# A two-layer graph attention stage: the node update spread over neighbouring passes, a table load of its own, another order of products, own rows added on VectorE

## The chip, the core and the metric

One Trainium2 chip, one core. The metric is the device time of one execution in microseconds (us); the table below has the median of three runs. The engines are TensorE (PE in the rows; PEld is its weight load), VectorE (DVE), ScalarE (ACT), GpSimd (POOL) and SyncE (SP). DMA queues are fed by SP and by GpSimd.

## What is computed

The whole program is a graph network over 100000 nodes with 128 features and 50000 edges that are sorted by destination. First come three attention layers, in which every node also has an edge to itself, and then an edge and node network, each with a residual and a layer norm. The part that the change touches is attention layers 1 and 2 on the edge slots and, run between their steps, the last node update of the nodes. Cut to what matters:

```
def gat_conv(x, src, dst, n, W, att_src, att_dst, bias, concat):
    xp = (x @ W).reshape(n, H, C)                       # H = 4, C = 32
    e = leaky_relu(a_src[src] + a_dst[dst], 0.2)        # edges and self loops
    ex = exp(e - segment_max(e)[dst]);  s = segment_sum(ex)
    return segment_sum(xp[src] * (ex / s[dst])) + bias
h = relu(gat_conv(x, ..., W1, ...));  h = relu(gat_conv(h, ..., W2, ...))
x = layernorm(x + gat_conv(h, ..., W3, ...))
agg = segment_max(relu([x[src], x[dst], w] @ W1 + b1) @ W2 + b2)
out = layernorm(x + relu([x, agg] @ U1 + c1) @ U2 + c2)
```

A node without an incoming edge has `agg` 0; its update needs no edge, and it is this update, `layernorm(x + relu(x @ U1a + c1) @ U2 + c2)`, that runs for groups of 512 nodes inside attention layers 1 and 2.

## The kernel before

`attend` is called once for each of the two layers. The edge slots stand as 392 columns of 128; a pass handles R = 8 columns (1024 slots), so a layer has 49 passes. In each pass two halves ("lanes" 0 and 1) of four columns go through PSUM. One pass also takes one group of 512 nodes through the node update.

Each engine runs its own instruction stream. A stream is written by a function `slot(j, k)` that lists the engine's steps, and each step is given with a lag: `at_lap(step, j, k, 2)` in slot k does the step for pass k-2. `laps` writes out nine slots, then a loop over slots, then three more slots (four for SP) to drain. Engines meet only at semaphores, and within an engine nothing overtakes. So a step's place in `slot` and its lag together set when it can run.

The steps, by engine, are these.

- SP: `inputs` loads the destination ids (`a_ids`, line 964) and the rows of the slots' own destination nodes (`a_dst`, line 971). `load_x1` loads the group for the node update (`a_y`, line 984) once `store_fin` of four passes before has landed. `store_fin` (line 991, lag 3) waits for `fin_done` of the `norm` step and stores the finished group. `store_rows` (line 977, lag 4) stores the pass's result rows. All of these stand in one queue in this order.
- GpSimd: eight indirect gathers per pass (line 946) of the source rows, once `msg_done` of four passes before has come.
- TensorE, edge part: `turn_in` transposes `a_dst` (layer 1 only), `project` multiplies it by W1, `turn_q` and `turn_peak` transpose the logits and their maxima, `denominators` and (layer 2) `spread_logits` are eight small products each with the mask `a_same`. `mix` (lines 1062 and 1063) makes for each column the sum of two products: messages times mask and own rows times mask. `multiply` takes the result by the next layer's weights. `project` and `multiply` share the one PSUM tile `a_pW`, and so each waits for the other's copy to SBUF.
- TensorE, node part: `turn_x1`, `times_u1` and `times_u2`.
- ScalarE copies each result from PSUM (`take_dT`, `take_projections`, `rectify`, `take_rows`, `take_x1`, `take_u`), does `exponentials` (Exp), `take_root` (Sqrt of the variance) and `norm` (line 1185), which ends the node update of a group. Exp and Sqrt each bring a table load when the other came before.
- VectorE: `logits`, `divide`, `peaks`, `build_same` (the mask, from `a_ids`; in layer 2 also a product with `a_dst`), `shift`, `weigh` (line 1289: one 128x1024 product for the messages and one for the own rows), and for the node part `residual` (line 1298, then moments) and `coefficients` (line 1306).

## Time and profile before

| | |
|---|---|
| median of 3 runs | 5697.44 us (5697.18 to 5703.08) |
| the profiled execution | 5700.36 us |
| its span, first to last instruction | 5698.6 us |
| busy share of PE, DVE, ACT, POOL | 77%, 58%, 47%, 55% |
| mean granted TensorE clock | 0.881 |
| DMA, mean | 159 GB/s |

The program is a row of stages, and the page's shares are means over all of them. The two stages that matter here lie between 1213 and 2288 us (layer 1, with its number of rows and seam) and between some 2290 and 3204 us (layer 2). How long a pass takes in them is read from the timeline, what they wait for from the waits view inside such a stretch.

### The profile page before, as it was taken

How to read it: one execution, taken by the hardware profiler on the slowest of the kernel's cores; microseconds unless marked ns; L12 is line 12 of the kernel's file. 1: busy time of each engine (PE TensorE's matmuls, PEld its weight loads, DVE VectorE, ACT ScalarE, POOL GpSimd, SP SyncE). 2: the span in 40 equal slices, each digit the busy share in tenths (PEclk: the TensorE clock that was granted, in tenths of full speed). 3: DMA queues.
4: the chain of work that ended last, by engine and by line, in shares of the span. 5: the costliest groups of instructions: out<-in, count | busy, mean ns of one | idle time of the engine just before them, and what ended most of it. 6: DMA issues, size and time to landing. Idle time of an engine off the chain costs nothing. (4 is left out here: it accounts for less than half of the span.)

```text
span 5698.6 us, 106568 instructions
## 1 busy us (share of the span) xinstructions
PE 4392.6 (77%) x29107; PEld 3754.2 (66%) x29392; DVE 3278.5 (58%) x12098; ACT 2684.9 (47%) x5352; POOL 3109.7 (55%) x3164
## 2 busy tenths in 40 slices
PE   4689999948777777488888455554999979888886
PEld 3588899947777776477777443333999965444443
DVE  4356666634444443455555477777777756555654
ACT  2356666625555554245554354442666643333332
POOL 1467777763333331444444276642666647777776
PEclk9799999968888888588888777786999989999998
DMA  7999977734444443355565387772656643323331
GB/s 105 180 289 316 306 226 227 223 114 134 122 130 133 128 127 99 107 166 160 162 170 158 93 242 222 219 212 82 192 185 189 185 130 104 95 92 95 95 96 61
DMA packets 871008, 907.96 MB, mean 159 GB/s; under 512 B 193677, under 2 KB 601301, under 8 KB 870720
## 3 DMA queue, kind: packets, MB, share of 16 engines
q1 hardware_dynamic: 681776, 746.88, 43.6%
q0 software_dynamic: 88576, 156.29, 10.5%
q10 hardware_dynamic: 100368, 1.61, 1.6%
q8 instruction: 101, 1.65, 0.1%
q14 instruction: 187, 1.53, 0.1%
HBM read 482.26 MB, written 430.59 MB: 160 GB/s over the span
## 5 line engine op out<-in xcount | busy, mean ns | idle before, releaser
L946 POOL DMA_INDIRECT a_src<-table,k_src_i x392 | 372.8, 951 | 611.5 <-DVEq L1292 503.9
L1882 POOL TENSOR_TENSOR c_z<-c_sd,c_al 128x512 f32<-128x512 f32 x392 | 437.7, 1149 | 358.6 <-DVEq L1980 176.9
L946 POOL DMA_INDIRECT a_src<-table,k_gsrc_t_i x392 | 373.3, 952 | 435.1 <-DVEq L1292 325.1
L606 POOL DMA_INDIRECT d_xd<-in_x,k_dst_i x392 | 373.0, 952 | 319.2 <-issue 128.9
L1549 POOL DMA_INDIRECT w_src<-table,k_gsrc_i x392 | 374.8, 956 | 192.0 <-issue 101.5
L2152 POOL DMA_INDIRECT out_rows<-e_fin,k_first_i x392 | 387.3, 988 | 125.2 <-issue 118.8
L611 POOL DMA_INDIRECT table<-k_slot,k_mapped_i x392 | 383.0, 977 | 126.8 <-issue 126.8
L2145 POOL DMA_INDIRECT e_src<-table,k_gsrc_i x392 | 384.2, 980 | 119.5 <-issue 118.3
L1904 PE MATMUL c_pm<-k_W,c_zT 128*128 128x128 f32 x3136 | 413.7, 275 | 0.0
L1904 PEld LDWEIGHTS c_pm<-k_W,c_zT 128*128 128x128 f32 x3136 | 380.8, 192 | 0.0
L1942 ACT ACTIVATE c_zT<-c_pz 128x512 f32<-128x512 f32 x392 | 233.7, 596 | 268.9 <-PE c_pz L1895 268.9
L1052 PE MATMUL a_pd<-a_w,a_same 128*128 128x4 f32 x1568 | 239.2, 285 | 147.1 <-ACT a_w L1143 147.1
L1052 PEld LDWEIGHTS a_pd<-a_w,a_same 128*128 128x128 f32 x1568 | 230.8, 233 | 164.1 <-ACT a_w L1143 164.1
L1062 PE MATMUL a_pX<-a_same,a_msg 128*128 128x128 f32 x1568 | 320.7, 288 | 0.0
L1063 PE MATMUL a_pX<-a_same,a_own 128*128 128x128 f32 x1568 | 313.8, 283 | 0.0
L1895 PE MATMUL c_pz<-k_ident,c_z 128*128 128x128 f32 x1568 | 236.8, 274 | 49.5 <-POOL c_z L1882 35.7
L1306 DVE RECIPROCAL a_rstd<-a_rstd 128x4 f32<-128x4 f32 x98 | 17.4, 178 | 426.5 <-ACT a_rstd L1179 426.5
L1298 DVE TENSOR_TENSOR a_y<-a_pY,a_y 128x512 f32<-128x512 f32 x98 | 67.8, 692 | 333.5 <-PE a_pY L1096 333.3
L1062 PEld LDWEIGHTS a_pX<-a_same,a_msg 128*128 128x128 f32 x1568 | 259.0, 207 | 0.0
L1063 PEld LDWEIGHTS a_pX<-a_same,a_own 128*128 128x128 f32 x1568 | 251.7, 202 | 0.0
L768 ACT ACTIVATE d_r<-d_p 128x544 f32<-128x544 f32 x196 | 119.3, 624 | 266.2 <-SPq L650 208.4
L501 DVE TENSOR_SCALAR d_x<-d_y,d_aggr,d_rstd 128x128 f32<-128x128 f32 x784 | 225.4, 368 | 16.6
(455 smaller groups left out, 12280.9 us busy)
## 6 DMA issues: line engine op xcount, KB each, us to landing
table<-d_r SPq DMA_DIRECT2D x196, 288.0 KB
table<-a_r SPq DMA_DIRECT2D x98, 576.0 KB, 4.1
table<-d_r SPq DMA_DIRECT2D x196, 272.0 KB
d_xin<-in_x SPq DMA_DIRECT2D x196, 256.0 KB
table<-d_x SPq DMA_DIRECT2D x196, 256.0 KB
a_ids<-edge_dst_row SPq DMA_DIRECT2D x98, 512.0 KB, 6.0
w_own<-table SPq DMA_DIRECT2D x98, 288.0 KB
a_dst<-table SPq DMA_DIRECT2D x49, 544.0 KB
```

The lines of the kernel that those rows point to most:

```text
L606: g.indirect_dma_start(xd[i][:, t, :], None, A["x"][:, :], bass.IndirectOffsetOnAxis(ap=K["dst_i"][:, n * MG + t:n * MG + t + 1], axis=0)) ...
L611: g.indirect_dma_start(T["t1_flat"][:, :], bass.IndirectOffsetOnAxis(ap=K["mapped_i"][:, col:col + 1], axis=0), K["slot"][:, col:col + 1], ...
L946: g.indirect_dma_start(S[i][:, t, :], None, rows[:, :], bass.IndirectOffsetOnAxis(ap=idx[:, col:col + 1], axis=0)).then_inc(arrived[i], 16)
L1052: ins = nc.tensor.matmul(pd[:, t * H:(t + 1) * H], same[i][:, t, :], w[c][:, 0, :, t], start=True, stop=True)
L1062: nc.tensor.matmul(pX[b][:, t * P:(t + 1) * P], msg[c][:, at_t, :], same[i][:, at_t, :], start=True, stop=False)
L1063: ins = nc.tensor.matmul(pX[b][:, t * P:(t + 1) * P], own[c][:, at_t, :], same[i][:, at_t, :], start=False, stop=True)
L1549: g.indirect_dma_start(S[i][:, t, :], None, T[3][:, :], bass.IndirectOffsetOnAxis(ap=K["gsrc3_i"][:, col:col + 1], axis=0)).then_inc(arriv ...
L1882: nc.gpsimd.tensor_tensor(z[b][t][:, :, :], sd[i][:, t, :].unsqueeze(1).to_broadcast([P, H, P]), al[b][:, t, :].unsqueeze(2).to_broadcast( ...
L1895: ins = nc.tensor.transpose(pz[t][:, h * P:(h + 1) * P], z[b][t][:, h, :], K["ident"][:, :])
L1904: ins = nc.tensor.matmul(pm[b][:, t * P:(t + 1) * P], zT[b][t][:, h * P:(h + 1) * P], K["W3"][:, h * P:(h + 1) * P], start=(h == 0), stop= ...
L2145: g.indirect_dma_start(S[n % RING][:, t, :], None, T[4][:, :], bass.IndirectOffsetOnAxis(ap=K["gsrc_i"][:, col:col + 1], axis=0)).then_inc ...
L2152: g.indirect_dma_start(out[:, :], bass.IndirectOffsetOnAxis(ap=K["first_i"][:, col:col + 1], axis=0), fin[n % RING][:, t, :], None, bounds ...
```

## The change

Four things change, all in `attend`.

1. The node update's steps move. On VectorE `residual` goes from the head of the slot to behind `shift`, and `coefficients` gets lag 2 in place of 1. On ScalarE `take_u` comes first and with lag 1, `take_root` follows `rectify` of lane 0 with lag 2, and `norm` gets lag 3 in place of 2 and stands ahead of `take_rows` of lane 1. On TensorE `times_u2` gets lag 1 and stands behind `mix` of lane 0, `turn_x1` stands behind `multiply` of lane 0, and `times_u1` ends the slot.
2. A step `ready_exp` is added: an Exp of one element per partition right behind the Sqrt, which brings the Exp table load to that place.
3. The products of TensorE come in a new order.
4. `own` is one buffer in place of two. VectorE adds it to `msg` after a drain (one 128x1024 add), and `mix` does one product per column.

SP's and GpSimd's streams are the same as before, row for row.

```diff
-        msg, own = ([sb(f"{s}{c}", [P, R, P]) for c in two] for s in ("msg", "own"))
+        warm = sb("warm", [P, 1])
+        msg, own = [sb(f"msg{c}", [P, R, P]) for c in two], sb("own", [P, R, P])
...
-                        nc.tensor.matmul(pX[b][:, t * P:(t + 1) * P], msg[c][:, at_t, :], same[i][:, at_t, :], start=True, stop=False)
-                        ins = nc.tensor.matmul(pX[b][:, t * P:(t + 1) * P], own[c][:, at_t, :], same[i][:, at_t, :], start=False, stop=True)
+                        ins = nc.tensor.matmul(pX[b][:, t * P:(t + 1) * P], msg[c][:, at_t, :], same[i][:, at_t, :], start=True, stop=True)
...
+                def ready_exp(n, k, j):
+
+                    nc.scalar.activation(warm[:, :], K["eps"][:, :], ACT.Exp)
+
...
                     for u in groups:
-                        at_lap(lambda n, k, j: take_root(n, k, j, u), j, k, 1)
+                        at_lap(lambda n, k, j: norm(n, k, j, u), j, k, 3)
                     at_lap(lambda n, k, j: take_rows(n, k, j, 1), j, k, 3)
-                    for u in groups:
-                        at_lap(lambda n, k, j: norm(n, k, j, u), j, k, 2)
...
+                    v.drain()
+                    nc.vector.tensor_tensor(msg[c][:, :, :], msg[c][:, :, :], own[:, :, :], ALU.add)
                     v.drain().then_inc(msg_done, 1)
...
                 def slot(j, k):
-                    for u in groups:
-                        at_lap(lambda n, k, j: residual(n, k, j, u), j, k, 1)
                     at_lap(logits, j, k, 1)
                     at_lap(divide, j, k, 2)
                     at_lap(peaks, j, k, 1)
                     at_lap(build_same, j, k)
                     at_lap(shift, j, k, 1)
+                    for u in groups:
+                        at_lap(lambda n, k, j: residual(n, k, j, u), j, k, 1)
                     at_lap(weigh, j, k, 2)
                     for u in groups:
-                        at_lap(lambda n, k, j: coefficients(n, k, j, u), j, k, 1)
+                        at_lap(lambda n, k, j: coefficients(n, k, j, u), j, k, 2)
```

ScalarE, layer 1, end of one slot and start of the next, before: `take_projections` of lane 1, Sqrt, `take_rows` of lane 1 and `norm`, which is of pass k-2.

```order
L1138 ACTIVATE a_dproj<-a_pW 128x544 [waits a1_projected,a1_msg_done]
L1179 ACT_TABLE_LOAD
L1179 ACTIVATE a_rstd<-a_aggr,k_eps_col 128x4 [waits a1_var]
L1162 ACTIVATE a_r<-a_pW 128x4x136 [waits a1_rows_done]
L1185 ACTIVATE a_y<-a_y,a_rstd 128x128 [waits a1_coefs]
L1185 ACTIVATE a_y<-a_y,a_rstd 128x128 x3
L1147 ACTIVATE k_num<-a_pX 128x4x2 [waits a1_mixed]
L1152 ACTIVATE a_hT<-a_pX,k_b_col 128x512 [waits a1_rows_done]
L1131 ACTIVATE a_dT<-a_pT 128x512 [waits a1_turned_d]
L1170 ACTIVATE a_xT<-a_pY 128x512 [waits a1_turned_x]
```

The same place after; line 1191 is `norm`, now of pass k-3, line 1185 is `ready_exp`, line 1133 `take_dT`.

```order
L1140 ACTIVATE a_dproj<-a_pW 128x544 [waits a1_projected,a1_msg_done]
L1191 ACTIVATE a_y<-a_y,a_rstd 128x128 [waits a1_coefs]
L1191 ACTIVATE a_y<-a_y,a_rstd 128x128 x3
L1164 ACTIVATE a_r<-a_pW 128x4x136 [waits a1_rows_done]
L1176 ACTIVATE a_uT<-a_pY,k_c_col 128x512 [waits a1_upd]
L1149 ACTIVATE k_num<-a_pX 128x4x2 [waits a1_mixed]
L1154 ACTIVATE a_hT<-a_pX,k_b_col 128x512 [waits a1_rows_done]
L1181 ACT_TABLE_LOAD
L1181 ACTIVATE a_rstd<-a_aggr,k_eps_col 128x4 [waits a1_var]
L1185 ACT_TABLE_LOAD
L1185 ACTIVATE a_warm<-k_eps_col 128x1
L1133 ACTIVATE a_dT<-a_pT 128x512 [waits a1_turned_d]
```

Both table loads now stand between `rectify` and `take_dT` of lane 0, and `norm` belongs to a pass one older.

SP, layer 1, one slot's turn, which is the same row for row in both kernels (but for the line numbers): the store of the finished group, the store of the rows, then the next slot's three loads.

```order
L991 DMA out_rows<-a_y 128x512 [waits a1_fin_done]
L977 DMA table<-a_r 128x8x144 [waits a1_took_r]
L964 DMA a_ids<-edge_dst_row 128x1024 [waits a1_built]
L971 DMA a_dst<-slot_x 128x8x128 [waits a1_turned_d]
L984 DMA a_y<-table 128x512 [waits a1_fin_stored30]
```

Nothing moves here. In slot k the first row waits for `norm` of pass k-3, and the third and fourth rows are the loads of pass k+1.

TensorE, layer 1, after, from `times_u2` (line 1096) on: `turn_q` (1043), `turn_in` (1018), `mix` (1063), `turn_peak` (1047), `project` (1028), `multiply` (1075).

```order
L1096 MATMUL a_pY<-k_U,a_uT 128x128 x4
L1043 MATMUL a_pq<-k_ident,a_q 128x128 [waits a1_q_done]
L1018 MATMUL a_pT<-k_ident,a_dst 128x128 [waits a1_took_dT,a1_d_in0]
L1018 MATMUL a_pT<-k_ident,a_dst 128x128 x3
L1063 MATMUL a_pX<-a_same,a_msg 128x128 [waits a1_took_h,a1_msg_done]
L1063 MATMUL a_pX<-a_same,a_msg 128x128 x3
L1047 MATMUL a_pq<-k_ident,a_peak 128x128 [waits a1_peaked]
L1028 MATMUL a_pW<-k_W1A,a_dT 128x136 [waits a1_took_r,a1_took_dT]
L1028 MATMUL a_pW<-k_W1A,a_dT 128x136 x3
L1018 MATMUL a_pT<-k_ident,a_dst 128x128 [waits a1_took_dT,a1_d_in0]
L1018 MATMUL a_pT<-k_ident,a_dst 128x128 x3
L482 MATMUL a_pW<-k_wide_parts,k_ones 128x272 [waits a1_took_p,a1_took_h]
```

Before, `turn_in` of lane 0 came right behind `mix` of lane 0, and `turn_x1`, `turn_q`, `project` followed; now `mix` of lane 1 and `turn_peak` stand between `turn_in` and `project`.

## Rows read from the trace of the kernel before

**Rows 1.** Windows, one stretch in layer 1, one in layer 2.

```profile
core 0: us, PE busy (x) PEld busy (x) DVE busy (x) ACT busy (x) POOL busy (x), PEclk, DMA share, GB/s
...
1600.00:1800.00 200.00, 160.60 (x1018) 147.97 (x1027) 84.31 (x272) 102.21 (x190) 73.25 (x78) 0.80 0.45 127
...
2600.00:2800.00 200.00, 167.74 (x1118) 156.92 (x1131) 107.82 (x352) 98.76 (x209) 90.79 (x96) 0.86 0.56 160
```

**Rows 2.** Timeline, DVE: first and last `residual` of layer 1, then of layer 2.

```profile
start us, us, engine line op out<-in xcount [idle before <-releaser]
1226.86 0.69 DVE L1298 TENSOR_TENSOR a_y<-a_pY,a_y 128x512 f32<-128x512 f32 x1 [8.66 <-PE a_pY L1096]
...
2241.23 0.69 DVE L1298 TENSOR_TENSOR a_y<-a_pY,a_y 128x512 f32<-128x512 f32 x1 [2.61 <-PE a_pY L1096]
...
2350.47 0.69 DVE L1298 TENSOR_TENSOR a_y<-a_pY,a_y 128x512 f32<-128x512 f32 x1 [9.99 <-PE a_pY L1096]
...
3168.30 0.69 DVE L1298 TENSOR_TENSOR a_y<-a_pY,a_y 128x512 f32<-128x512 f32 x1 [2.96 <-PE a_pY L1096]
```

**Rows 3.** Waits from 1600 to 1700 us: total, times, longest.

```profile
DVE a_rstd L1306 <- ACT a_rstd L1179: 37.2, 5, 8.8
...
SPq L990 <- ACT a_y L1185: 86.7, 5, 18.7
```

**Rows 4.** Timeline of a pass in layer 1, ACT and SP queue.

```profile
1626.46 1.64 ACT L1185 ACTIVATE a_y<-a_y,a_rstd 128x128 f32<-128x128 f32 x4
...
1632.94 0.62 ACT L1138 ACTIVATE a_dproj<-a_pW 128x544 f32<-128x544 f32 x1 [1.72 <-PE a_pW L1027]
...
1628.26 0.35 SPq L991 DMA_DIRECT2D out_rows<-a_y  x1
1628.98 0.41 SPq L977 DMA_DIRECT2D table<-a_r  x1
1630.08 0.35 SPq L964 DMA_DIRECT2D a_ids<-edge_dst_row  x1
1630.79 0.49 SPq L971 DMA_DIRECT2D a_dst<-slot_x  x1
1631.62 0.55 SPq L984 DMA_DIRECT2D a_y<-table  x1
```

**Rows 5.** DMA view, 1628 to 1640 us; last, 2800 to 2900: us to landing.

```profile
a_dst<-slot_x SPq DMA_DIRECT2D x1, 512.0 KB, 6.5
...
a_y<-table SPq DMA_DIRECT2D x6, 256.0 KB, 7.7
```

**Rows 6.** Timeline, PE, layer 1; the last at half clock.

```profile
1608.18 0.60 PE L1017 MATMUL a_pT<-k_ident,a_dst 128*128 128x128 f32 x4
...
1610.61 1.19 PE L1027 MATMUL a_pW<-k_W1A,a_dT 128*128 128x136 f32 x8
...
1614.83 0.40 PE L482 MATMUL a_pW<-k_wide_parts,k_ones 128*128 128x272 bf16 x2
1615.06 1.09 PE L1075 MATMUL a_pW<-k_W2A,a_hT 128*128 128x136 f32 x8
...
1620.46 2.16 PE L1027 MATMUL a_pW<-k_W1A,a_dT 128*128 128x136 f32 x8
```

**Rows 7.** Windows of PE alone after idle time: busy, granted clock, DMA share, GB/s.

```profile
1232.00:1233.00 1.00, 0.93 (x4) 0.50 0.28 72
...
1237.00:1238.00 1.00, 0.14 (x1) 0.58 0.64 194
```

**Rows 8.** Timeline of layer 2: `spread_logits`, and first of eight gathers.

```profile
2803.19 1.85 PE L1037 MATMUL a_pL<-a_ml,a_same 128*128 128x8 f32 x16
...
2806.30 0.94 POOL L946 DMA_INDIRECT a_src<-table,k_gsrc_t_i  x1 [8.32 <-DVEq L1292]
```

**Rows 9.** Page, part 5: own rows' product; timeline, DVE: the 128x1024 operation.

```profile
L1063 PE MATMUL a_pX<-a_same,a_own 128*128 128x128 f32 x1568 | 313.8, 283 | 0.0
...
1637.37 1.22 DVE L1289 TENSOR_TENSOR a_own<-a_dproj,a_al 128x1024 f32<-128x1024 f32 x1
```

More of the change, by code:

```diff
@@ L1101, in slot @@
                     at_lap(lambda n, k, j: mix(n, k, j, 0), j, k, 3)
+                    for u in groups:
+                        at_lap(lambda n, k, j: times_u2(n, k, j, u), j, k, 1)
+                    at_lap(turn_q, j, k, 1)
                     if first:
                         at_lap(lambda n, k, j: turn_in(n, k, j, 0), j, k)
-                    for u in groups:
-                        at_lap(lambda n, k, j: turn_x1(n, k, j, u), j, k)
-                    at_lap(turn_q, j, k, 1)
+                    at_lap(lambda n, k, j: mix(n, k, j, 1), j, k, 3)
+                    at_lap(turn_peak, j, k, 1)
                     if first:
                         at_lap(lambda n, k, j: project(n, k, j, 0), j, k)
-                    at_lap(lambda n, k, j: mix(n, k, j, 1), j, k, 3)
-                    if first:
                         at_lap(lambda n, k, j: turn_in(n, k, j, 1), j, k)
-                    at_lap(turn_peak, j, k, 1)
-                    for u in groups:
-                        at_lap(lambda n, k, j: times_u1(n, k, j, u), j, k)
                     at_lap(lambda n, k, j: multiply(n, k, j, 0), j, k, 3)
@@ L1117, in slot @@
                         at_lap(spread_logits, j, k)
-                    at_lap(denominators, j, k, 1)
+                    for u in groups:
+                        at_lap(lambda n, k, j: turn_x1(n, k, j, u), j, k)
                     if first:
                         at_lap(lambda n, k, j: project(n, k, j, 1), j, k)
-                    at_lap(lambda n, k, j: multiply(n, k, j, 1), j, k, 3)
+                        at_lap(denominators, j, k, 1)
+                        at_lap(lambda n, k, j: multiply(n, k, j, 1), j, k, 3)
+                    else:
+                        at_lap(lambda n, k, j: multiply(n, k, j, 1), j, k, 3)
+                        at_lap(denominators, j, k, 1)
                     for u in groups:
-                        at_lap(lambda n, k, j: times_u2(n, k, j, u), j, k)
+                        at_lap(lambda n, k, j: times_u1(n, k, j, u), j, k)
                 laps(pe, slot, 3)
@@ L1189, in slot @@
                 def slot(j, k):
+                    for u in groups:
+                        at_lap(lambda n, k, j: take_u(n, k, j, u), j, k, 1)
                     at_lap(lambda n, k, j: rectify(n, k, j, 0), j, k, 3)
+                    for u in groups:
+                        at_lap(lambda n, k, j: take_root(n, k, j, u), j, k, 2)
+                    if groups:
+                        at_lap(ready_exp, j, k, 1)
                     if first:
                         at_lap(lambda n, k, j: take_dT(n, k, j, 0), j, k)
+                    at_lap(lambda n, k, j: rectify(n, k, j, 1), j, k, 3)
+                    if first:
+                        at_lap(lambda n, k, j: take_projections(n, k, j, 0), j, k)
+                        at_lap(lambda n, k, j: take_dT(n, k, j, 1), j, k)
+                    at_lap(exponentials, j, k, 1)
+                    at_lap(lambda n, k, j: take_rows(n, k, j, 0), j, k, 3)
                     for u in groups:
@@ L1195, in slot @@
                     if first:
-                        at_lap(lambda n, k, j: take_projections(n, k, j, 0), j, k)
-                    at_lap(lambda n, k, j: rectify(n, k, j, 1), j, k, 3)
-                    if first:
-                        at_lap(lambda n, k, j: take_dT(n, k, j, 1), j, k)
-                    for u in groups:
-                        at_lap(lambda n, k, j: take_u(n, k, j, u), j, k)
-                    at_lap(lambda n, k, j: take_rows(n, k, j, 0), j, k, 3)
-                    at_lap(exponentials, j, k, 1)
-                    if first:
                         at_lap(lambda n, k, j: take_projections(n, k, j, 1), j, k)
                     for u in groups:
-                        at_lap(lambda n, k, j: take_root(n, k, j, u), j, k, 1)
+                        at_lap(lambda n, k, j: norm(n, k, j, u), j, k, 3)
                     at_lap(lambda n, k, j: take_rows(n, k, j, 1), j, k, 3)
-                    for u in groups:
-                        at_lap(lambda n, k, j: norm(n, k, j, u), j, k, 2)
                 laps(act, slot, 3)
@@ L1287, in weigh @@
                     mine = dp[i] if first else D[i]
-                    for rows, k_of, z in ((S[i], 0, msg[c]), (mine, 1, own[c])):
+                    for rows, k_of, z in ((S[i], 0, msg[c]), (mine, 1, own)):
                         nc.vector.tensor_tensor(z[:, :, :].rearrange("p t (h c) -> p t h c", h=H),
```

2 lines of the change are left out of this document (1 added, 1 removed).

## The prediction, as it was put on record

> **What bounds the kernel now.** I read the windows first, to see whether any engine is full in the two stages. None is: in layer 1 PE is busy 160.6 of 200 us at a mean granted clock of 0.80, VectorE 84, ScalarE 102, and the DMA engines carry 0.45 of what they can; in layer 2 it is 167.7, 107.8, 98.8 and 0.56 [rows 1]. So a pass is as long as a chain of waits. Its length comes from the timeline: 48 passes from 1226.86 to 2241.23 us are 21.13 us each in layer 1, and 48 from 2350.47 to 3168.30 us are 17.04 us in layer 2 [rows 2]. The waits view names the chain: VectorE waits up to 8.8 us for the Sqrt, 37.2 us in five passes [rows 3], and everything that VectorE has to do in the next slot (logits, peaks, exponentials, denominators, the projection of lane 1, then Sqrt again) is queued behind that. The change cuts this chain: with lag 2 for `take_root`, `coefficients` and with lag 1 for `times_u2`, no step of the node update waits for one of the same slot in a row.
>
> The last thing to read is what has slack now. SP waits for `norm` 86.7 us in those five passes [rows 3]. It then issues in a row the store of the group, the store of the rows and the three loads [rows 4]. Since `norm` has lag 2 before, the loads behind it are those for the pass after next, so they have over a whole pass to land. That slack is what the change spends, and I follow it below.
>
> **The change part by part.**
>
> *Own rows added by VectorE.* PE loses 16 of the product instructions per pass. They hold 313.8 us of busy time in 98 passes [rows 9], overlapped, so 3.2 us a pass is the upper bound; two lanes at a clock of 2.4 GHz take it for less. VectorE gets one more 128x1024 operation at 1.22 us [rows 9], with a drain. A pass of layer 2 has 107.8 / 11.7 = 9.2 us of VectorE work [rows 1]; with 1.2 us more and some 2.5 us of drains and issue it stays under 13.5 us. Neither matters as long as the pass is longer, and I put both at nothing on the path. If the cover were gone, 1.3 us a pass would be due.
>
> *Table loads.* Two per pass before and two after. They now stand between `rectify` and `take_dT` of lane 0. They cost the path nothing if `take_dT` waits for something later than they end, which is so below.
>
> *Node update in steps one pass apart.* This removes the chain of the Sqrt. It would leave each layer to its engines: in layer 1 the products and the copies through `a_pW` in turn, about 14.4 us, in layer 2 VectorE at about 13.1 us. That would be the result if loads were free.
>
> *What comes last instead: `norm` with lag 3.* SP's queue is the same row for row. In slot k it stops at the store of pass k-3, which waits for `norm` of pass k-3, and behind it stand the loads of pass k+1. Before, that `norm` ran in slot k-1; now it runs near the end of slot k. The loads of pass k+1 are then issued at the very end of slot k, and slot k+1 wants `a_dst` almost at once, ahead of its own `norm`. That closes a loop: `norm`, store and loads, transposes of `a_dst`, ..., `norm`. Its length is the new pass.
>
> The DMA part of the loop: `norm` ends at 1626.46 + 1.64 = 1628.10; the load of `a_dst` is issued at 1630.79 [rows 4] and lands 6.5 us later [rows 5], which is 9.2 us after `norm`. In that trace GpSimd had just ended its gathers. After the change `msg_done` comes about 2 us ahead of `norm` in layer 1 and 2 us behind it in layer 2, so the eight gathers (1.25 us apart, some 10 us from their first [rows 8]) lie in the same time as the loads. In layer 2, where they half do so now, `a_y` takes 7.7 us [rows 5], so it lands 3.5 + 7.7 = 11.2 us after `norm`, and `a_dst` stands one place ahead of it. The bounds are 9.2 and 11.2 us. I take 10.2, as `a_dst` is ahead of `a_y` in the same queue.
>
> Why the middle can be too low stands in the Trainium skill, "DMA: Bandwidth & Descriptors", section "Queues, rings and completion order": an engine takes turns between the queue rows that have work. By that the gathers get all they ask for while they last, the load would be near the upper bound, and both layers 1 us a pass longer. The widening of the layer 2 landing in [rows 5] speaks for it, its small size against it.
>
> The rest of the loop in layer 1, at full clock [rows 4, 6]: `turn_in` 0.6; `mix` of lane 1 and `turn_peak`, which now stand between it and `project` (priced as another eight product instructions, 0.9, and 0.1; `take_dT` hides in them) 1.0; `project` 1.2; copy 0.7 with its latencies; bias and `multiply` 1.3 (1614.83 to 1616.15); copy 0.7; `project` of lane 1 1.3; half a microsecond of its copy until `norm` can follow; `norm` 1.64; gaps 0.2. The sum is 9.1, and the loop 19.3 us.
>
> But the clock will not be full. PE has after `norm` only the last `multiply`, `times_u1`, `mix`, `times_u2` and `turn_q` to do, about 4 us, and then stands idle for 6 us until `a_dst` is there. After an idle time the trace shows PE at work from 1232.07 on at a granted 0.50 (1.2 GHz), and full clock only from 1237.9 on, 5.8 us later [rows 7]. `project` takes 2.16 us at half clock against 1.19 [rows 6]. So `turn_in`, `mix` and `project` of lane 0 run at half: 0.4 + 1.0 + 1.0 = 2.4 us more. Loop: 19.3 + 2.4 = 21.7 us, where 21.13 us stood. The bounds are 18.3 (landing 9.2, full clock) and 23.9 (landing 11.2, and bias and `multiply` at half too, 1.2 more).
>
> Layer 2 has no `turn_in`; its `build_same` takes `a_dst` at the end. From landing: product with `a_dst` and drain 0.35; `spread_logits` 1.85 [rows 8]; `turn_x1` 0.6 [rows 6]; copy 0.6 [rows 4]; `norm` 1.64 [rows 4]; gaps 0.3; the sum is 5.35. Landing as above 10.3 (544 KB). Loop: 15.65 us, where 17.04 us stood. PE is idle there about 2.6 us ahead of `spread_logits`; with half clock in it the loop would be some 2 us longer. Bounds: 14.5 and 18.3 (landing 11.2).
>
> *Sum.* Layer 1: 49 x (21.7 - 21.13) = +28 us. Layer 2: 49 x (15.65 - 17.04) = -68 us. Other stages, filling and draining: nothing. Together -40 us. The profiled execution took 5700.4 us with a span of 5698.6; it would be 5660. The median of the runs lies 2.9 us under it, so the forecast is 5657 us.
>
> **The rivals.**
>
> *The loads are hidden after all* (the slots slide against each other so that SP is passed early). Then the engines bound: 14.4 and 13.1 us a pass, 49 x (6.7 + 3.9) = 520 us less, 5180 us. Against it: SP's order leaves no freedom, and the first row of its turn waits for a `norm` that stands behind this slot's work on `a_dst`. Chance 0.06.
>
> *The clock stays full in layer 1*, because the busy spell before the idle time carries over or the idle time is shorter than I think. Layer 1 takes 19.3 us a pass, 118 us less than forecast: 5539 us. For it: in layer 2 the low spells are short already, mean clock 0.86 [rows 1]. Chance 0.20.
>
> *Slower: the clock stays at half through the whole loop.* The mechanism is the gap in PE while it waits for `a_dst`, the place is `multiply` of lane 0 in layer 1 and `spread_logits` with `turn_x1` in layer 2. Layer 1 comes to 22.9 us (+59 us to the forecast) and layer 2 to 17.0 us (+66): 5782 us. With layer 1 alone it is 5716 us. It decides from a loop in layer 1 that is 1.4 us over the 21.13 of today, while layer 2 wins what I forecast. The Trainium skill, "TensorE: Matmul & The Clock Gate", section "What's actually happening", speaks for this: throttled is the default state and activity is what releases it. So a change that lines up PE's idle time in one gap is punished where the next work is the critical one. In [rows 7] the trace agrees. Chance 0.22, a third of it beyond 5750 us.
>
> *My forecast*, 0.52, with a range of its own from 5600 to 5705 us: a landing 0.7 us off in either layer makes 34 us.
>
> **How the numbers follow.** A measurement of this kernel can tell 0.2% from no change, 11 us, so the borders are 5686 and 5709 us. Faster: 0.06 + 0.20 + 0.40 of my own case, 0.66. Within: 0.10 of my case and 0.03 of the slower rival, 0.13. Slower: 0.19 of that rival and 0.02 of mine, 0.21. The range goes from 5530, which takes in the rival with the full clock, to 5750 us; what is left out is the hidden loads, the far part of the slower rival and a few hundredths.
>
> **What would show it.** In the profile after: the wait of VectorE for the Sqrt is gone. The longest wait of PE in layer 1 is at `turn_in`, released by the DMA of `a_dst`, and it is 5 to 7 us in each pass; if it is not there, the loop is not the bound and the first rival holds. The granted clock is 0.5 in the windows from that wait to `project`. SP issues the load of `a_dst` within 3 us of `norm` and its transposes follow 9 to 11 us after `norm`. In layer 2 the mask product waits for `a_dst` or `a_ids`, and `spread_logits` follows it at once. Passes are 21.7 and 15.7 us long. VectorE's `weigh` has three operations of 1.2 us and nobody waits for the third. If layer 1 is shorter with the wait at `turn_in` in place, the price of the clock or of the landing was wrong; if layer 2 is not shorter by a microsecond or more, the landing was.

## The result, and the profile after

The changed kernel takes 5683.3 us (median of 16 runs, 5666.5 to 5705.6), the kernel before on the same chip 5703.1 us (16 runs, 5693.4 to 5711.2). The ratio is 0.9968, 95% interval 0.9957 to 0.9979: the change is worth some 18 us, and the medians lie 19.8 us apart. The forecast was 40 us faster, a ratio of 0.993.

The page first. PE has 16 product instructions less in each pass and VectorE one operation more. No engine is full.

```profile
span 5681.4 us, 104061 instructions
...
PE 4289.1 (75%) x27824; PEld 3601.6 (63%) x27824; DVE 3394.8 (60%) x12196; ACT 2694.1 (47%) x5450; POOL 3130.7 (55%) x3164
...
L1018 PE MATMUL a_pT<-k_ident,a_dst 128*128 128x128 f32 x392 | 91.0, 377 | 371.2 <-DMA a_dst<-slot_x 371.2
```

The last row is the new limit in one line: over layer 1 PE stands idle for 371.2 us in front of its transposes of `a_dst`, released by the DMA. The windows and the waits of the stretches that [rows 1] and [rows 3] show of before:

```profile
core 0: us, PE busy (x) PEld busy (x) DVE busy (x) ACT busy (x) POOL busy (x), PEclk, DMA share, GB/s
1600.00:1800.00 200.00, 130.05 (x855) 117.08 (x854) 94.04 (x273) 100.75 (x192) 71.08 (x72) 0.81 0.45 123
2600.00:2800.00 200.00, 174.14 (x995) 156.75 (x995) 128.45 (x373) 103.66 (x231) 95.39 (x97) 0.76 0.59 170
```

```profile
engine line waited for: us in total, times, longest us
...
PE a_pT L1018 <- DMA a_dst<-slot_x: 28.9, 4, 8.4
...
DVE a_same L1228 <- DMA a_ids<-edge_dst_row: 14.9, 4, 5.0
```

The wait of VectorE for the Sqrt, 37.2 us in [rows 3], is gone, and waits for loads stand in its place. In layer 2 the clock fell from 0.86 to 0.76.

The loop can be followed row by row in layer 1's timeline. ScalarE and SP's queue, then PE (columns as in [rows 2]; the first two rows are ScalarE, the second a table load that is already done when PE gets its data):

```profile
1630.14 1.64 ACT L1191 ACTIVATE a_y<-a_y,a_rstd 128x128 f32<-128x128 f32 x4
...
1638.35 1.28 ACT L1185 ACT_TABLE_LOAD   x1
```

```profile
1631.93 0.36 SPq L992 DMA_DIRECT2D out_rows<-a_y  x1
1632.66 0.41 SPq L978 DMA_DIRECT2D table<-a_r  x1
1633.77 0.35 SPq L965 DMA_DIRECT2D a_ids<-edge_dst_row  x1
1634.47 0.41 SPq L972 DMA_DIRECT2D a_dst<-slot_x  x1
```

```profile
1636.82 0.27 PE L1043 MATMUL a_pq<-k_ident,a_q 128*128 128x128 f32 x1
1642.92 1.11 PE L1018 MATMUL a_pT<-k_ident,a_dst 128*128 128x128 f32 x4 [5.83 <-DMA a_dst<-slot_x]
1643.82 1.91 PE L1063 MATMUL a_pX<-a_same,a_msg 128*128 128x128 f32 x8
...
1645.74 2.02 PE L1028 MATMUL a_pW<-k_W1A,a_dT 128*128 128x136 f32 x8
...
1648.78 1.09 PE L1075 MATMUL a_pW<-k_W2A,a_hT 128*128 128x136 f32 x8
```

`norm` ends at 1631.78, `a_dst` is issued at 1634.47 and its transposes begin at 1642.92, 11.1 us after `norm`. Over the 39 passes between 1350 and 2200 us that distance is 10.0 to 12.0 us, mean 11.0, and PE's idle time in front of the transposes is 4.8 to 8.4 us, mean 7.0. Then PE works at half clock (2.02 us for `project`, which takes 1.19 at full clock) until about 1648.5, and at full clock after that. The granted clock says the same:

```profile
core 0: us, PE busy (x), PEclk, DMA share, GB/s
1642.00:1648.00 6.00, 5.08 (x24) 0.50 0.15 48
1649.00:1655.00 6.00, 5.66 (x48) 1.00 0.05 12
```

The load itself got slower. It took 6.5 us to land in [rows 5] and takes 8.3 us here, with GpSimd's eight gathers, 1.25 us apart, beside it (`--dma` view of 1628 to 1640 us, then the timeline's first gather):

```profile
a_dst<-slot_x SPq DMA_DIRECT2D x1, 512.0 KB, 8.3
```

```profile
1631.23 0.94 POOL L947 DMA_INDIRECT a_src<-table,k_src_i  x1 [13.52 <-DVEq L1301]
```

In layer 2 VectorE is what waits for the loads: for `a_dst` in 31 and for the ids in 24 of the passes between 2350 and 3133 us. In the rest neither load is waited for.

```profile
DVE a_ml L1233 <- DMA a_dst<-table: 34.0, 31, 1.9
DVE a_same L1228 <- DMA a_ids<-edge_dst_row: 32.0, 24, 2.7
```

A pass of layer 2 whose load is late looks like this. The product behind the wait takes 3.40 us, the denominators 3.41, each nearly twice what it takes at full clock:

```profile
2689.19 3.40 PE L1038 MATMUL a_pL<-a_ml,a_same 128*128 128x8 f32 x16 [2.66 <-DVEq L1235]
...
2695.14 3.41 PE L1053 MATMUL a_pd<-a_w,a_same 128*128 128x4 f32 x16
```

**Where the time went.** The spans of the stages in us, before and after, each from one issue of a queue to a later one that both traces have:

| stage | before | after | difference |
|---|---|---|---|
| up to layer 1 | 1212.5 | 1211.9 | -0.6 |
| layer 1, with its seam | 1075.9 | 1073.8 | -2.1 |
| layer 2, with its seam | 915.7 | 877.4 | -38.3 |
| weighing the edges, with the seam | 728.0 | 726.4 | -1.6 |
| combine (first `c_own` to first `e_src`) | 721.8 | 746.6 | +24.8 |
| messages | 1044.7 | 1045.3 | +0.6 |

(The whole span goes from 5698.6 to 5681.4 us, -17.2.) The two layers win 40.4 us together. The combine stage, whose code was not touched, gives 24.8 of it back. ("Combine" is a later step of the program; `first c_own` is its first load of own rows and `first e_src` the first gather of the stage behind it.) Its two ends in the trace of after (the columns are minimum, median and maximum ns of one, then first and last start in us):

```profile
L1859 SPq DMA_DIRECT2D c_own<-table x98: 405/405/741, 3889.5 to 4586.5; - x98
...
L2154 POOL DMA_INDIRECT e_src<-table,k_gsrc_i x392: 941/961/1092, 4636.1 to 5620.6; - x196
```

And in the trace of before, the same issues:

```profile
L1850 SPq DMA_DIRECT2D c_own<-table x98: 405/405/737, 3932.1 to 4604.0; - x98
```

```profile
L2145 POOL DMA_INDIRECT e_src<-table,k_gsrc_i x392: 943/978/1078, 4653.9 to 5638.0; - x196
```

### The profile page after: what moved, and what is told of

It is laid out like the page before. It is cut to its first block and busy times, and to the rows that moved or that the text cites. A ratio compares the mean times of both kernels' runs of the same rounds, so it can differ in the third digit from the quotient of the medians.

```text
span 5681.4 us, 104061 instructions
## 1 busy us (share of the span) xinstructions
PE 4289.1 (75%) x27824; PEld 3601.6 (63%) x27824; DVE 3394.8 (60%) x12196; ACT 2694.1 (47%) x5450; POOL 3130.7 (55%) x3164
## 3 DMA queue, kind: packets, MB, share of 16 engines
q0 software_dynamic: 88576, 156.29, 10.5%
## 5 line engine op out<-in xcount | busy, mean ns | idle before, releaser
L947 POOL DMA_INDIRECT a_src<-table,k_gsrc_t_i x392 | 388.4, 991 | 389.7 <-DVEq L1301 279.5
L1018 PE MATMUL a_pT<-k_ident,a_dst 128*128 128x128 f32 x392 | 91.0, 377 | 371.2 <-DMA a_dst<-slot_x 371.2
L1018 PEld LDWEIGHTS a_pT<-k_ident,a_dst 128*128 128x128 f32 x392 | 65.8, 195 | 381.9 <-issue 289.3
L1063 PE MATMUL a_pX<-a_same,a_msg 128*128 128x128 f32 x1568 | 273.6, 333 | 9.0 <-DVEq L1301 9.0
L1228 DVE TENSOR_TENSOR a_same<-a_ids,k_dst_col 128x1024 f32<-128x1024 f32 x98 | 120.1, 1225 | 203.2 <-DMA a_ids<-edge_dst_row 194.3
L794 DVE COPY d_r<-d_p 128x32 f32<-128x32 f32 x196 | 37.5, 191 | 331.2 <-PE d_p L736 329.1
L501 DVE TENSOR_SCALAR d_x<-d_y,d_aggr,d_rstd 128x128 f32<-128x128 f32 x784 | 224.8, 368 | 16.6
L475 PE MATMUL w_po<-k_parts,k_ones 128*128 128x512 bf16 x98 | 47.0, 479 | 235.7 <-ACT w_uT L1653 235.7
```

The lines of the kernel that those rows point to most:

```text
L947: g.indirect_dma_start(S[i][:, t, :], None, rows[:, :], bass.IndirectOffsetOnAxis(ap=idx[:, col:col + 1], axis=0)).then_inc(arrived[i], 16)
L1063: ins = nc.tensor.matmul(pX[b][:, t * P:(t + 1) * P], msg[c][:, at_t, :], same[i][:, at_t, :], start=True, stop=True)
```

## The experiments

Two questions. Is the pass in both layers bound by the loop `norm`, SP's queue, landing, PE at half clock, as predicted? And what is it in the combine stage that costs 25 us? "Pace" is the distance of `residual` from pass to pass, in the middle 32 passes unless the mean over all 48 intervals is named. It is 21.8 us in layer 1 and 16.6 in layer 2 in the changed kernel, 21.3 and 17.0 in the kernel before.

**Early loads.** The store that waits for `norm` is put one pass later, and ahead of the group's load `load_x1`. So the edge loads of pass k+1 no longer stand behind the `norm` that runs in slot k, but behind the one of the slot before.

```diff
                     at_lap(inputs, j, k)
+                        at_lap(lambda n, k, j: store_fin(n, k, j, u), j, k, 4)
                         at_lap(lambda n, k, j: load_x1(n, k, j, u), j, k)
-                        at_lap(lambda n, k, j: store_fin(n, k, j, u), j, k, 3)
                     at_lap(store_rows, j, k, 4)
```

> The changed kernel, with SP's order alone altered: the store of the finished group gets lag 4 and stands ahead of the group's load, so that the ids and the own destination rows of pass k+1 are issued behind norm of pass k-4, one slot earlier. Load theory (the loop norm, loads, transposes of a_dst, norm bounds both layers): PE's wait for a_dst (5.8 us a pass in layer 1) vanishes, layer 1 falls from 21.75 to 14.5 to 16 us a pass and layer 2 from 16.3 to 13.2 to 14.5, so 5683 - 49 x 6.5 - 49 x 2.5 = about 5240 us (5180 to 5330). Clock theory (the half clock alone is what costs, the loads are only a symptom): at most 2.4 us a pass less in layer 1, nothing in layer 2, 5565 us. VectorE theory (the added 128x1024 operation bounds layer 2): layer 2 stays at 16.3.

5276.2 us, ratio 0.9249 (0.9233 to 0.9264). Pace 15.2 and 14.0 us, both inside what was expected. In 1600 to 1700 us no wait for `a_dst` or `a_ids` is left, and the clock in layer 1 is nearly full (columns as above):

```profile
1600.00:1800.00 200.00, 167.70 (x1249) 149.08 (x1249) 138.30 (x403) 144.82 (x282) 105.40 (x108) 0.96 0.65 180
```

So the wait in SP's queue is shown as what held both layers up, in layer 1 in every pass from the third or fourth on and in layer 2 in those whose loads were late. In layer 1 PE then waits for ScalarE's copy of the first transposed rows, which stands behind the two table loads:

```profile
1700.23 1.19 PE L1028 MATMUL a_pW<-k_W1A,a_dT 128*128 128x136 f32 x8 [1.93 <-ACT a_dT L1133]
```

**Filled gap.** The changed kernel and its loop, but in layer 1 PE gets 24 products that feed nothing, to do while `a_dst` is on its way.

```diff
-                    pe.wait_ge(d_in[i], turns(j, k, held) * 16 + 16)
                     if later(n, 1) or b > 0:
                         pe.wait_ge(took_dT, n * 2 + b)
+                    if b == 0:
+                        for t in range(24):
+                            nc.tensor.matmul(pT[:, 0:P], K["ident"][:, :], K["ident"][:, :], start=True, stop=True)
+                    pe.wait_ge(d_in[i], turns(j, k, held) * 16 + 16)
```

> The changed kernel with 24 dummy products (128x128, into the bank that turn_in is about to write) in layer 1 ahead of the wait for a_dst, so that PE is busy in the gap. Some 5.3 us of work at full clock for a gap of 5.8 us. Load theory with the clock priced as on record: turn_in, mix and project of lane 0 run at full clock, 1.7 to 2.4 us less a pass, layer 1 from 21.75 to 19.4 to 20.0, 5683 - 49 x 2 = 5585 us. If the clock is no part of the loop: 21.75 stays, or rises by up to 1 us a pass where the dummies end after the landing (5683 to 5730 us).

5636.2 us, ratio 0.9874 (0.9829 to 0.9918). Layer 1 does what was expected: its pace is 19.8 us, and its stage takes 991.2 us, 82.6 less than in the changed kernel. More work made the pass two microseconds shorter. The window:

```profile
1600.00:1800.00 200.00, 177.15 (x1411) 163.67 (x1410) 103.53 (x300) 110.41 (x210) 78.21 (x82) 0.97 0.48 139
```

The clock is 0.97, against 0.81 in the changed kernel. The total missed its expectation by 51 us, and 20 of these are again in the combine stage, 766.7 us here (more on it below).

**Own rows on PE again.** The rest of the change stays.

```diff
-                        ins = nc.tensor.matmul(pX[b][...], msg[c][...], same[i][...], start=True, stop=True)
+                        nc.tensor.matmul(pX[b][...], msg[c][...], same[i][...], start=True, stop=False)
+                        ins = nc.tensor.matmul(pX[b][...], own[c][...], same[i][...], start=False, stop=True)
...
-                    v.drain()
-                    nc.vector.tensor_tensor(msg[c][:, :, :], msg[c][:, :, :], own[:, :, :], ALU.add)
```

> The changed kernel with part 4 undone: own rows as a second product on PE, no add on VectorE. Load theory: mix of lane 1 stands between turn_in and project in the loop of layer 1 and runs at half clock there, so its second half of products adds 0.9 to 1.8 us a pass, 44 to 88 us; in layer 2 mix is not in the loop from the landing to norm, so nothing, or up to 0.5 us less since VectorE has 1.3 us less to do. About 5740 us (5710 to 5770). VectorE theory for layer 2: layer 2 gets 1.3 us a pass shorter, 64 us less, which cancels the rise in layer 1: 5683 us.

5740.5 us, ratio 1.0061 (1.0044 to 1.0078), as expected. Against the changed kernel layer 1 is 50.0 us longer (pace 23.0), which fits the eight more products that stand in its loop at half clock. Layer 2 is 13.6 us longer, where nothing or a little less was expected; why stays open. Combine is 16.2 us shorter, 730.4. (The part ahead of layer 1, the same in both, took 7.6 us more in this trace.)

**The kernel before with its loads late.** Its code, with SP stopping one slot earlier at the stores.

```diff
-                        at_lap(lambda n, k, j: store_fin(n, k, j, u), j, k, 3)
-                    at_lap(store_rows, j, k, 4)
+                        at_lap(lambda n, k, j: store_fin(n, k, j, u), j, k, 2)
+                    at_lap(store_rows, j, k, 3)
```

> The kernel before, with SP's two stores at lags 2 and 3 in place of 3 and 4, which puts the loads of pass k+1 behind norm of pass k-2, at the end of slot k, as late against their use as in the changed kernel; nothing else. Load theory: in layer 1 a pass becomes landing (9.2 to 11.1 us after norm) plus the way from turn_in to norm in the kernel before (1629.18 to 1649.74, 20.6 us): 30 to 31.5 us against 21.1; in layer 2 the ids and a_dst land some 2 to 4 us after they are wanted: 19 to 21 against 17.04. Together 5700 + 49 x 9.5 + 49 x 3 = 6310 us (6200 to 6450). If the lateness of loads is no cost by itself: 5700 us.

6533.5 us, one run. Layer 1 has a pace of 30.7 us (30.2 over all passes), as expected. Layer 2 has 25.5 (25.0) where 19 to 21 were expected, and the total lies above the 6200 to 6450 us of the expectation. I had followed `a_dst` there, but in the kernel before `turn_x1` stands early in PE's slot, so it is `a_y` that PE waits for, and nearly all of the slot lies behind it:

```profile
PE a_pY L1085 <- DMA a_y<-table: 19.8, 3, 8.9
```

That suggests what the new order of products is for: with the node update cut apart, `turn_x1` has to stand late. No run has the changed kernel with the old order, so what the order is worth by itself is not shown.

**Without the placed table load.** The load for the exponentials comes where the first exponential asks for it.

```diff
-                    if groups:
-                        at_lap(ready_exp, j, k, 1)
```

> The changed kernel without the table load of the exponentials placed in the gap: the load happens where the first exponential asks for it, between the copies of the transposed sums and the exponentials. My theory for layer 1: in the middle of the stage the pass is bound by the way from the norm's copy through the SP queue to the landed rows and then through TensorE, ScalarE and VectorE; a table load of 1.28 us put back on this way, of which the row copies hid some part before, costs 0.5 to 1.3 us a pass: pace 21.8 goes to 22.3 to 23.1, the total to 5705 to 5745 (48 passes, 20 to 60 us), with layer 2 unchanged within 0.3 us a pass. Rival (the placed load only fills a place in which ScalarE would have been loading anyway, since the first exponential waits for TensorE and VectorE): pace 21.6 to 21.9, total 5675 to 5695.

5717.7 us, ratio 1.0014 (1.0001 to 1.0026). Pace 22.4 in layer 1; from its first to its last `residual` it takes 1039.8 us against 1012.1. In layer 2 the pace falls a little, from 16.6 to 16.2 us, 0.1 us more than the 0.3 that the expectation left it. The load is now in the loop, between the copy of lane 1's sums and the `norm` that everything waits for:

```profile
1641.14 0.59 ACT L1133 ACTIVATE a_dT<-a_pT 128x512 f32<-128x512 f32 x1
1641.75 1.28 ACT L1145 ACT_TABLE_LOAD   x1
1643.04 0.26 ACT L1145 ACTIVATE a_w<-a_dd 128x64 f32<-128x64 f32 x1
...
1645.68 1.63 ACT L1191 ACTIVATE a_y<-a_y,a_rstd 128x128 f32<-128x128 f32 x4
```

**The changed kernel once more**, and then with **PE's stream padded** to its old length, for the combine stage.

```diff
+                if not first:
+                    for t in range(208):
+                        nc.tensor.matmul(pq[:, 0:P], K["ident"][:, :], K["ident"][:, :], start=True, stop=True)
```

> The changed kernel once more, unaltered, for the stage that the change does not touch: the combine stage (first own row c_own to first edge source e_src) took 721.8 us in the kernel before and 746.6 after, 750.1 with the early loads, 766.7 with the filled gap, 730.4 and 731.6 where TensorE's stream is as long as before's. Theory A (the stage's time is a property of the program: how long an engine's stream of instructions is up to the stage's loop): it comes again at 744 to 749, total 5675 to 5695. Rival B (it is a property of the single run): anywhere from 720 to 767, with no relation to the 746.6.

> The changed kernel with 208 products that feed nothing, written out behind layer 2's last pass on TensorE, so that TensorE's stream again has as many instructions as before's up to the combine stage. Their results are overwritten and not read. By themselves they cost some 15 to 50 us at the end of each attention layer's last pass, so the total says nothing and the combine stage alone is read. Theory A (the stage depends on where in its stream TensorE's loop lies): the combine stage goes back to 720 to 733. Rival B (the stage depends on something else that the change moved, as VectorE's longer stream or the state in which the chip comes out of layer 2): it stays at 743 to 750.

5697.0 and 5752.1 us, one run each. Combine takes 746.8 us the second time (746.6 the first), so it is the program and not the run. With 208 products put in, as many as the change took out of PE's stream, it takes 750.8 (the expectation further down has it as 751.5), so the shorter PE stream is not the cause. My first idea fell, and what was left to compare was VectorE. The built programs of the four kernels with the own rows on PE have 5298 VectorE instructions each, and those with VectorE's addition in both layers 5350. The 52 more are 26 written-out passes in the two layers with an addition and a drain each. The combine loop lies behind them. VectorE's rows at a turn of that loop, about every 100 us, before:

```profile
4221.92 0.17 DVE L1978 COPY c_al<-k_alpha 128x16 f32 x1 [3.18 <-issue]
...
4321.12 0.18 DVE L1978 COPY c_al<-k_alpha 128x16 f32 x1 [3.40 <-issue]
```

and after:

```profile
4184.64 0.17 DVE L1987 COPY c_al<-k_alpha 128x16 f32 x1 [3.18 <-issue]
...
4187.69 0.17 DVE L1988 COPY c_joined<-k_joined 128x4 f32 x1 [2.88 <-issue]
...
4288.26 0.17 DVE L1987 COPY c_al<-k_alpha 128x16 f32 x1 [3.31 <-issue]
...
4291.14 0.17 DVE L1988 COPY c_joined<-k_joined 128x4 f32 x1 [2.70 <-issue]
```

Before, there is one stall a turn, of some 3.2 us, in which VectorE waits for nothing that the profile shows. After the change there is a second one right behind it. PE has such a stall at a turn of its own in both kernels. Before, it stands idle for that one alone (2.67 us at 4229.43). After:

```profile
4191.06 0.89 PE L1924 MATMUL c_pd<-k_ident,c_own 128*128 128x128 f32 x4 [2.02 <-DVEq L2009]
...
4195.37 1.11 PE L1904 MATMUL c_pz<-k_ident,c_z 128*128 128x128 f32 x4 [3.41 <-issue]
```

PE stands idle twice there, the first time for VectorE, and goes on at half clock (1.11 us where it took 0.65). From one `c_al` to the next the turn takes 103.6 us where it took 99.2, and five turns make 22 of the 25 us.

**VectorE's stream made longer**, in a kernel whose combine stage was short (early loads, own rows on PE, below) by 52 instructions, and in the changed kernel by 204, which is 256 more than before has. The addition is 26 or 102 times

```diff
+                        nc.vector.tensor_copy(rden[:, 0, 0:1], K["eps"][:, :])
+                        v.drain()
```

behind layer 2's last pass. Each has one run.

> Early loads with the own rows on TensorE (5239.7 us, combine stage 724.2 us), and behind layer 2's last pass 26 copies of one element with a drain each on VectorE: 52 instructions, as many as the changed kernel has more than the kernel before on VectorE. The combine stage is read, from the first c_own to the first e_src. So far it took 721.8, 724.2, 730.4 and 731.6 us in the four kernels whose VectorE stream has 5298 instructions, and 745.0, 746.6, 746.8, 750.1, 751.5 and 766.7 in the six runs of kernels with 5350; padding TensorE's stream did not move it. Theory A (the stall at the turn of the combine loop depends on where in VectorE's stream the loop lies): 743 to 752, with a second stall of 2 to 3 us at the copy of c_joined at every turn. Rival B (it is the own rows' buffer or the additions in the attention layers themselves, by memory place or by state): it stays at 720 to 732, one stall of 3.2 us a turn, at c_al.

> The changed kernel with 102 copies of one element with a drain each behind layer 2's last pass on VectorE: 5554 instructions, 256 more than the kernel before has and 204 more than the changed kernel. Theory A in a sharper form (instructions reach the engine in blocks of a power of two of at most 256 instructions, and what matters is where the loop lies in a block): the combine stage goes from 746.6 back to 720 to 733. If only the length matters and not in blocks: any value, 720 to 770. Rival B (not the position): 743 to 750. The copies themselves cost some 10 to 25 us at layer 2's end, so the total is not read.

The first takes combine from 724.2 to 753.2 us, a microsecond past the expected 743 to 752, the second from 746.6 back to 730.9. Neither edit touches the combine stage or a pass of a layer. The stalls follow. With 52 instructions more:

```profile
3806.57 0.17 DVE L1990 COPY c_al<-k_alpha 128x16 f32 x1 [3.24 <-issue]
...
3809.49 0.17 DVE L1991 COPY c_joined<-k_joined 128x4 f32 x1 [2.75 <-issue]
```

With 256 more than before, one a turn:

```profile
4259.41 0.17 DVE L1991 COPY c_al<-k_alpha 128x16 f32 x1 [3.21 <-issue]
...
4358.61 0.18 DVE L1991 COPY c_al<-k_alpha 128x16 f32 x1 [3.20 <-issue]
```

So 25 us hang on where in VectorE's stream the combine loop lies. That more instructions can also take the stall away, as the second run shows, speaks for a place within some block and not for a length; how large such a block is, and what stalls the engine, stays open (5324 instructions, below, have one stall as well).

VectorE's stream is not the only one. The 20 us that the filled gap's combine stage takes on top go with a second stall at PE's own turn, one product behind the first. Its PE stream is longer by 24 products in each written-out pass of layer 1:

```profile
4127.29 0.47 PE L1907 MATMUL c_pz<-k_ident,c_z 128*128 128x128 f32 x1 [3.85 <-issue]
4130.51 0.90 PE L1907 MATMUL c_pz<-k_ident,c_z 128*128 128x128 f32 x3 [2.75 <-issue]
```

The same pair stands at all five turns of that trace, and at none of the changed kernel's. It is read from the rows; no run moved it.

The totals of the two runs, 5310.8 and 5747.8 us, are of a chip on which the kernel before took 5756.0. In the traces taken there, the part ahead of layer 1 is 42 to 54 us longer than in those of the kernels that they are compared with.

**Early loads and own rows on PE**, both edits from above.

> The early loads (edge loads of the next pass put ahead of the row loads and of the stores in SP's stream, 5276 us) together with the own rows added by TensorE again instead of VectorE. Without the queue of SP in the pass, layer 1 is bound by ScalarE's way (pace 15.1) and layer 2 by VectorE and TensorE in turn (14.0), TensorE at half clock. Theory: the own product is 16 more small products on TensorE, 1.8 us at half clock, against one 1.2 to 1.3 us addition of VectorE taken away: layer 1 +0 to +0.9 us a pass, layer 2 +0 to +0.8, total 5276 to 5350. Rival (VectorE alone bounds both layers there, so that taking its addition away is a gain): layer 2 pace 12.8 to 13.8, total 5210 to 5270.

5239.7 us, ratio 0.9176 (0.9154 to 0.9198). The rival had it right for layer 2, and more than right: its mean pace is 12.6 us (12.8 to 13.8 expected) against 14.1 with the addition on VectorE. Layer 1 goes the other way, 15.9 against 15.0. In layer 2 with early loads alone `mix` waits for the addition in most passes, 8.0 us in twelve of the fourteen of this window. Behind such a wait of 0.64 us its eight products took 2.07 us, where those of the other lane took 1.06. Without the addition that wait is gone and the clock is up. Window 2200 to 2400 us, here and then with early loads alone:

```profile
2200.00:2400.00 200.00, 197.05 (x1546) 184.19 (x1543) 149.91 (x476) 136.39 (x304) 137.69 (x128) 0.96 0.78 223
```

```profile
2200.00:2400.00 200.00, 180.69 (x1146) 161.03 (x1147) 149.97 (x439) 119.80 (x268) 109.68 (x114) 0.84 0.68 198
```

**Each layer its own way**: early loads, the addition on VectorE in layer 1, on PE in layer 2. And the same with ScalarE's first copy ahead of the two table loads.

```diff
+                        nc.tensor.matmul(..., msg[c][...], same[i][...], start=True, stop=first)
+                        if not first:
+                            nc.tensor.matmul(..., own[c][...], same[i][...], start=False, stop=True)
...
+                    if first:
+                        v.drain()
+                        nc.vector.tensor_tensor(msg[c][:, :, :], msg[c][:, :, :], own[c][:, :, :], ALU.add)
```

> Early loads, own rows added by VectorE in layer 1 and by TensorE in layer 2, each where it was shorter: layer 1's stage took 778 us with VectorE's addition and 830 with TensorE's; layer 2's 769 and 698. Theory (the two layers do not depend on each other): 778 + 698, the total 5239.7 - 52 = 5188 plus 0 to 25 in the combine stage, since VectorE's stream has 5324 instructions now: 5185 to 5215. Rival (the gain of TensorE's addition in layer 2 came from the clock that layer 1 left behind): layer 2 at 735 to 770, total 5225 to 5285.

> The same, and in layer 1 ScalarE copies the first transposed sums ahead of the two table loads (Sqrt, exponential) instead of behind them. With early loads TensorE waits 11.6 us in six passes for that copy. Theory: the pass of layer 1 gets 0.3 to 1.3 us shorter, 15.1 to 13.8 to 14.8, total 15 to 60 us below the kernel beside it. Rival (the loads then stand ahead of rectify of lane 1, for which lane 1's product waits just as much): within 10 us of it, or 10 to 30 slower.

The first has a ratio of 0.9125 (0.9108 to 0.9143) to the kernel before, the best of all: 5250.4 us where before takes 5756.0. On the chip of the earlier runs (5705.6) that ratio makes 5206 us, inside the 5185 to 5215 expected. From first to last `residual` the layers take 712.0 us (717.9 with early loads alone) and 609.7 (604.7 in the kernel with PE's), so each keeps its gain beside the other. Combine, with 5324 VectorE instructions, is at 731.4. The second is 29 us slower, ratio 0.9174 (0.9145 to 0.9203), with a mean pace in layer 1 of 15.5 against 14.8. The shorter pass that its theory promised did not come, so this copy alone is not what bounds layer 1. The rival held: the table loads then stand ahead of `rectify` of lane 1.

## Why the prediction was half right

- *What bounds the kernel before, and that the change cuts it*: right. The wait for the Sqrt is gone.
- *The loop that takes its place*: right, in its links and in its place. With the loads taken out of it, layer 1 falls from 21.8 to 15.2 us and layer 2 from 16.6 to 14.0 (forecast 14.4 and 13.1 for the engines alone). In layer 2 it closes only in part of the passes.
- *Landing*: forecast 10.2, bounds 9.2 and 11.2; measured 11.0 as a mean. The upper bound was the better choice. From issue to landing the load takes 6.7 us in layer 1 of the kernel before and 6.8 us in that kernel with its loads late, both with no gather beside it, and 8.4 us in the changed kernel, with five or six gathers beside it (medians). So the gathers, and not the lateness, go with the longer landing. The trace agrees with the rule that the prediction cites for this from the Trainium skill ("DMA: Bandwidth & Descriptors", "Queues, rings and completion order"), that an engine takes turns between the queue rows that have work.
- *Rest of the loop in layer 1*: forecast 11.5 (9.1 and 2.4 for the clock), measured 21.8 - 11.0 = 10.8. This miss and that of the landing nearly cancel, which is luck: 21.7 was forecast, 21.8 measured. That the clock is half from the wait to `project` and full from then on is in the rows, and the filled gap gives the price: 2.0 us a pass against the 2.4 of the sum. The rival of a full clock would have had 19.3; the filled gap made it 19.8.
- *Layer 2*: 15.65 forecast, 16.3 measured as the mean of all passes. This term was mis-sized: -68 us were forecast and -38 measured. The landing was right, 10.5 us after `norm` as a mean of the 31 passes that wait for `a_dst` (forecast 10.3). What was short is the way from there to the end of `norm`: 6.8 us in the pass shown, for 5.35. I gave the half clock behind the gap as a bound, "some 2 us longer", and left it out of the value. The passes with a late load have it, 3.40 us for the products priced at 1.85 in [rows 8]. Leaving out the first three passes, which have it in both kernels, these are 15 of 46, so the mean lies a third of the way.
- *"Other stages, filling and draining: nothing"*: this is the step that failed, twice and in both directions. It was put at nothing without a reason. Filling and draining layer 1 was worth about 30 us: the loop through SP only closes when the first `norm` has come, while the chain of the Sqrt held from the first pass on. The intervals of `residual` at the start are 10.8, 12.4 and 18.9 us after and 19.5, 18.7 and 21.0 before, and the last is 13.1 against 20.9. So the mean of all 48 did not move (21.13 to 21.09) though the middle rose by half a microsecond: forecast +28, measured -2. The kernel with early loads, which has no such loop, starts with nearly the same two intervals, 10.7 and 12.4, and then has 15.1 where this one has 18.9. That speaks for the account; no run was made on it alone.

```profile
1234.40 0.69 DVE L1307 TENSOR_TENSOR a_y<-a_pY,a_y 128x512 f32<-128x512 f32 x1
...
1245.19 0.69 DVE L1307 TENSOR_TENSOR a_y<-a_pY,a_y 128x512 f32<-128x512 f32 x1
...
1257.55 0.69 DVE L1307 TENSOR_TENSOR a_y<-a_pY,a_y 128x512 f32<-128x512 f32 x1
```

  The other half is the combine stage, +25 us for a term of nothing. I looked for the change's effects only where its instructions run, and the runs with longer VectorE streams showed that they reach further.
- *The sum*: the two layers together were forecast at -40 and came to -40.4, but by a miss of +30 in layer 2 and one of -30 in layer 1. That their sum is right is luck. The combine stage then took 25 away, and the total is half the forecast.
- *Own rows by VectorE*: "I put both at nothing on the path", while the loop's sum counted eight products in `mix` and not sixteen. The second is what holds: the loop gains 1.2 us a pass from it, and the whole kernel 47 us of span, net of the 16 that it costs in combine. Without it the kernel is slower than before. The other parts were not undone one by one, but for the placed table load.
- *Table loads*: the forecast of no cost on the path was right for the loop of the changed kernel, and the cover is real: with the load put back to where the first exponential asks for it, a pass of layer 1 is 0.6 us longer.
- *What would show it*: most signs came as written. The wait at `turn_in` is 4.8 to 8.4 us and not 5 to 7, a pass of layer 2 is 16.3 and not 15.7 us long, and GpSimd's gathers do wait for the third operation of `weigh` (13.52 us in the row above), as they waited for the second one before.

## What to carry to other kernels

Before a step is put one pass later, ask which queue waits for it and what is queued behind: here the step's own chain was cut, and the loads queued behind its store in SP's stream set the pass. Moving two lines in that stream then brought the time 7.5% below the kernel before, where the change had brought 0.3%. Sum the first and last passes of a pipelined stage apart from its middle. And when instructions are added to or taken from an engine's stream, time the loops further down as well, since a turn of a loop can get dearer without a line of it being touched.

## What the runs showed of the chip that I had not expected

- A turn of the combine loop costs VectorE one stall of some 3.2 us or two (the second 2.0 to 3.3 us), by where the loop lies in the stream. It is so at five turns in each of the fourteen traces: one stall at 5298 (four kernels), 5324 (two) and 5554 instructions (one), two at 5350 (six kernels, one of them traced twice). The stage takes 721.8 to 732.0 us with one and 745.0 to 766.7 with two.
- 24 products that feed nothing, put into a gap of PE, made a pass 2 us shorter, while the granted clock went from 0.81 to 0.97.
- Products of few columns pay for half clock as wide ones do: the sixteen of `spread_logits`, 8 columns each, take 1.85 us [rows 8] or 3.40, the eight of 136 columns 1.09 or 2.02.
- A load of 512 KB lands in 6.7 us when no gather runs beside it and in 8.4 us beside five or six of them.
- The same 1.2 us addition of VectorE is a gain of 0.9 us a pass in layer 1 and a loss of 1.5 in layer 2, in one kernel (early loads).
